# A graph layer and a mixture of experts on one core: expert tiles in banks of their own, routing rounds between expert steps, shifted lags, loops written out

## Chip, core and metric

The kernel runs on one core of one Trainium2 chip. The metric is the time of one execution on the device, in microseconds (us).

## What is computed

Cut from the reference; LN is a layer norm over the row, N = 4096 rows of 256.

```python
mask = (adj > 0)                                  # 4096 x 4096 int32, 64 MB
agg  = mask @ LN(x) / max(sum(mask, 1), 1)
x    = x + relu(concat(LN(x) @ W_self + b_self, agg @ W_nb + b_nb) @ W_comb + b_comb)
xf   = LN(x)
top2 = top_k(xf @ Wg + bg, 2); w = softmax(top2 scores)
y_e  = gelu(xf @ W1[e] + b1[e]) @ W2[e] + b2[e]   # 8 experts, 256 -> 256 -> 256
out  = x + w0 * y_first + w1 * y_second
```

## The kernel before

**Stages.** A set-up stage loads x and normalises it into two fp16 halves (`z_hi`, `z_lo`), folds the weights and makes constants. The main loop runs over 32 tiles of 128 rows. Then come 46 expert tiles (`ET`) of 256 dispatched rows each, 23 (`EH`) for each half of the rows, and a tail that adds the two weighted expert rows of every row and writes the result.

**Main loop.** Each engine has its own `main_step(t)`, and a step works on several row tiles at once by fixed lags. PE's step t sums the neighbours of tile t in two halves of 32 products (L1050, L1051), does the combined product of tile t-2 (`PZ`, through the helper line L1059), transposes tile t-1 for it (`PA`, L1094, L1097) and tile t-4 for the routing (`PT`, L1106), and makes the logits of tile t-5 (`PL`). VectorE's step t reads the sums of tile t-3 (`AGG`, L797 to L806), makes the new x of tile t-5 (`X1`), the normalised row of tile t-6 (`NORM`, L792, and its low half at L813), the masks of tile t (L739) and their transposes (L746), so it runs two steps ahead of PE. ScalarE does the other half of the masks and the fp16 copies. The order on an engine is the order in its program; semaphores do the rest.

**Expert weights.** One expert's W1 and W2 (`wst`, 512 KB) come every four steps over SP's queue, which also carries half of each tile's adjacency rows (1 MB; the other 1 MB comes over POOL's queue). `load_expert(k)` waits until VectorE has split the weights of expert k-1 (`expert_lo`, L868, at the end of VectorE's step 4k) because they share the buffer. Then `expert_max(k)` (L849) takes maxima at the end of VectorE's step 4k+2 (`EMAX` = 2), PE sums them over the partitions with one small product in the middle of its step 4k+1 (`PM` = 1, L1075), and `expert_scales(k)` follows on VectorE in step 4k+3.

**Routing.** `choose(k)` (L881 on) picks the experts of four row tiles, PE ranks them, `slots(k)` turns ranks into row numbers, and POOL dispatches the rows to DRAM. `table(h)` makes the list of expert tiles of a half.

**Expert steps.** Step t on PE transposes tile t (L1146), makes the hidden product of tile t-1 (L1159) and the output product of tile t-2 (L1174). VectorE copies the transposes (L961), evicts the output of tile t-3 (L969), makes the low half of the hidden values (L975) and the row numbers for the scatter (L982) of tile t-1. ScalarE does the Gelu (L663) and the high half (L668). Each kind of PSUM tile has two buffers: transposes in banks 2 and 3, hidden in banks 0, 1, 6 and 7, outputs in banks 4 and 5. These banks are the routing's too, so PE does steps 0 to 37 of `main_step` first, then expert steps 0 and 1, then step 38, then the rest. SP loads the rows of tile t (L436) into one of four buffers, once VectorE's row numbers of tile t-4 are made. POOL scatters the outputs (L558). Much of every engine's program stands in engine loops (`Fori`) of four steps, on PE eight in the expert stage.

Of the kernel before, what the change touches and what calls it, by code (L numbers as in the profile page):

```python
# [15 lines left out]
P = 128  # L16
Q = 32
# [5 lines left out]
def gnn_moe_kernel(nc, x, adj, W_self, b_self, W_nb, b_nb, W_comb, b_comb, Wg, bg, W1, b1, W2, b2, out):  # L23
# [34 lines left out]
    with ExitStack() as ctx:  # L58
# [16 lines left out]
        lbank, rbank = [bank[3], bank[6]], bank[7]  # L75
# [135 lines left out]
        etp16 = [b_[:, :].bitcast(F16) for b_ in tps]  # L211

# [75 lines left out]
        GATE_STEPS = NT + SLOT - B + 1  # L288

        def steps(eng, step, peel, end, total=None, tail=0):  # L290

            total = NT if total is None else total
            run(eng, step, ((peel, total // B - tail),), end)

        def run(eng, step, loops, end, n=B, done=0):

            for a, b in loops:
                for t in range(done, n * a):
                    step(t, t, t)
                with eng.Fori(a, b) as k:  # L300
                    kreg[0], unroll[0] = k, n
                    for e in range(n):
                        step(n * k + e, e, None)
                done = n * b
            for t in range(done, end):
                step(t, t, t)


        LAST_RANKS, EARLY_PE, EARLY_DVE = NT + PR - B, 2, 1
        TAB1 = 7  # L310
# [64 lines left out]
        def _(sp):  # L375
# [72 lines left out]
            PADS = range(7, 7 + E)  # L448
            PAIRS = range(EH + 7, EH + 7 + 2 * Y, 2)
# [11 lines left out]
            run(sp, load_rows, ((4, 5), (6, 7)), ET)  # L461
# [11 lines left out]
        def _(pool):  # L473
# [66 lines left out]
            for s in range(GATE_STEPS + 1):  # L540
# [6 lines left out]
                for _ in range(1 if s < NT - 2 else 2):  # L547
                    if sent < B * ((s - SLOT) // B + 1):
                        dispatch(sent)
                        sent += 1  # L550

# [10 lines left out]
            steps(pool, scatter, 1, ET, ET)  # L562
# [11 lines left out]
        def _(act):  # L574
# [39 lines left out]
            def main_step(t, u, known):  # L614
# [4 lines left out]
                if live(known, EVAC):  # L619
# [4 lines left out]
                    sc.copy(aT[:, :], etp16[0]).then_inc(s_aev, 1)  # L624
# [22 lines left out]
            steps(act, main_step, 3, NT + LOGIT, tail=1)  # L647


            act.wait_ge(s_wd, 1)  # L650
            sc.activation(wexp[:, :], wdif[:, :], ACT.Exp).then_inc(s_wx, 1)

            sc.activation(unused[:, :], m100[:, :], ACT.Gelu)

            def expert_step(t, u, known):
                if known == TAB1:
                    act.wait_ge(s_tab, 4)
                ex = act.value_load(tab[0:1, 1, at(t)], min_val=0, max_val=E - 1)
                if known is None or known >= 2:
                    act.wait_ge(s_elo, t - 1)  # L660
                for h in range(KT):
                    act.wait_ge(s_ehp, 2 * t + h + 1)
                    sc.activation(ehid[:, u % 2, h, :], hps[2 * (u % 2) + h][:, 0:TT], ACT.Gelu,  # L663
                                  bias=b1c[:, bass.ds(ex, 1), h], scale=sc1[:, bass.ds(ex, 1)]).then_inc(s_eg, 1)
                act.wait_ge(s_eg, 2 * t + 2)
                if known is None or known >= 2:
                    act.wait_ge(s_eyp, t - 1)
                sc.activation(ehl[:, u % 2, 0].rearrange("p t n -> p (t n)"), ehid[:, u % 2].rearrange("p t n -> p (t n)"),  # L668
                              ACT.Copy, scale=shs[:, bass.ds(ex, 1)]).then_inc(s_ehi, 1)

            act.wait_ge(s_tab, 2)
            act.wait_ge(s_b12, 16)
            steps(act, expert_step, 2, ET, ET)

            with act.Fori(0, NG // 2) as k:
                act.wait_ge(s_o2, B * k + B)
                for g in range(G):
                    act.dma_start(out_v[g, bass.ds(k, 1)].rearrange("o c n -> (o c) n"),
                                  x_sb[Q * g:Q * g + Q, bass.ds(B * k, B), :].rearrange("p e d -> p (e d)")).then_inc(s_out, 16)
# [10 lines left out]
        def _(dve):  # L690
# [95 lines left out]
            def main_step(t, u, known):  # L786
# [24 lines left out]
                if live(known, NORM):  # L811
                    dve.wait_ge(s_hi2, i + 1)
                    v.tensor_tensor(row16[:, at(i), D:2 * D].rearrange("p o d -> p (o d)"), xh[:, (u - NORM) % 2, :],  # L813
                                    row16[:, at(i), 0:D].rearrange("p o d -> p (o d)"), ALU.subtract).then_inc(s_lo2, 1)
# [9 lines left out]
                if live(known, 0) and known not in (0, 1):  # L824
                    masks(t, u, known)
                    mask_transpose(t, u, known)
                if u % B == EMAX % B and live(known, EMAX):
# [5 lines left out]
                if live(known, SCORE):  # L833
                    i = t - SCORE
                    dve.wait_ge(s_lgp, i + 1)
                    v.scalar_tensor_tensor(lg[:, (u - SCORE) % B, :], lbank[(u - SCORE) % 2][:, 0:E], scw[:, 3:4], bg_bc[:, :],
# [5 lines left out]
                if known in (NT - 3, NT - 2, NT - 1):  # L842
                    table(0, known - NT + 3)
# [95 lines left out]
            steps(dve, main_step, 4, NT + HOT - B + 1, tail=1)  # L939


            v.tensor_tensor(wdif[:, :], m12[:, :, 1], m12[:, :, 0], ALU.subtract).then_inc(s_wd, 1)
# [265 lines left out]
```

## Time and profile before

| | |
|---|---|
| runs | 565.80, 569.85, 572.37 us; median 569.85 |
| profiled execution | 568.3 us, of which 566.5 us are the span from the first to the last instruction |
| busy share of the span | PE 81%, VectorE (DVE) 70%, GpSimd (POOL) 53%, ScalarE (ACT) 46% |
| mean granted PE clock | 0.958 of full speed |

The engines are named as in the profile. The span is the time from the first instruction to the last; the 1.8 us beside it are outside of the program. Busy shares are means over stages that differ much: the main loop, the routing after it, the expert tiles and the tail have different limits.

### The profile page before, as it was taken

How to read it: one execution, taken by the hardware profiler on the slowest of the kernel's cores; microseconds unless marked ns; L12 is line 12 of the kernel's file. 1: busy time of each engine (PE TensorE's matmuls, PEld its weight loads, DVE VectorE, ACT ScalarE, POOL GpSimd, SP SyncE). 2: the span in 40 equal slices, each digit the busy share in tenths (PEclk: the TensorE clock that was granted, in tenths of full speed). 3: DMA queues.
4: the chain of work that ended last, by engine and by line, in shares of the span. 5: the costliest groups of instructions: out<-in, count | busy, mean ns of one | idle time of the engine just before them, and what ended most of it. 6: DMA issues, size and time to landing. Idle time of an engine off the chain costs nothing.

```text
span 566.5 us, 14800 instructions
## 1 busy us (share of the span) xinstructions
PE 458.4 (81%) x4545; PEld 402.0 (71%) x4546; DVE 398.1 (70%) x1161; ACT 260.9 (46%) x389; POOL 302.3 (53%) x319
## 2 busy tenths in 40 slices
PE   0017999899999998999999999369898999999600
PEld 0015879689899897998998989347787888778500
DVE  5627664766877787777787885756675766799736
ACT  3774452545452633553536342445564656555311
POOL 4983323242456474564574733467565666566732
PEclk9999999899999999999999999959999999999955
DMA  9966999999999999899999915525674437855487
GB/s 253 259 203 138 260 281 290 266 288 265 268 261 302 278 281 293 228 274 255 257 275 261 286 58 170 197 83 172 204 221 131 150 110 249 297 172 159 118 296 215
DMA packets 52522, 127.80 MB, mean 226 GB/s; under 512 B 9975, under 2 KB 22908, under 8 KB 51328
## 3 DMA queue, kind: packets, MB, share of 16 engines
q1 hardware_dynamic: 33216, 71.62, 46.6%
q0 software_dynamic: 16752, 50.43, 29.8%
q10 hardware_dynamic: 2512, 5.24, 3.3%
q8 instruction: 19, 0.31, 0.2%
q14 instruction: 23, 0.19, 0.1%
HBM read 98.29 MB, written 32.63 MB: 231 GB/s over the span
## 4 chain that ended last, share of the span: by engine, by line
PE 25%; DVE 24%; DMA 20%; issue 12%; ACT 8%; POOL 5%; DVEq 2%; SPq 1%; ACTq 1%; POOLq 0%
PE bank L1159 7%; DMA wst<-in_L_ffn_W_dram 7%; DMA stage<-in_adj_dram,gidx 6%; PE bank L1174 5%; DVE x_sb L1001 4%; PE bank L1050 4%; PE bank L1051 4%; DMA stage<-in_adj_dram 3%; DMA stage<-dispatched 3%; PE bank L1059 2%; DVE mask L739 2%; PE bank L1146 2%; DVE stage L975 2%; POOL z_lo L527 2%; ACT mask L592 2%
## 5 line engine op out<-in xcount | busy, mean ns | idle before, releaser
L1050 PE MATMUL bank<-z_flat,maskT 128*128 128x257 f16 x1024 | 228.4, 274 | 0.0
L1051 PE MATMUL bank<-z_lo,maskT 128*128 128x256 f16 x1024 | 228.3, 273 | 0.0
L558 POOL DMA_INDIRECT pair_out<-rows,enum x92 | 96.9, 1053 | 53.5 <-issue 51.7
L1050 PEld LDWEIGHTS bank<-z_flat,maskT 128*128 128x128 fp8e4 x1024 | 100.3, 98 | 12.3
L1051 PEld LDWEIGHTS bank<-z_lo,maskT 128*128 128x128 fp8e4 x1024 | 100.3, 98 | 11.6
L544 POOL TENSOR_TENSOR rs<-ve,mhalf 128x1 f32<-128x1 f32 x32 | 42.4, 1325 | 115.3 <-DVE ve L823 115.3
L508 POOL DMA_INDIRECT stage<-in_adj_dram,gidx x64 | 66.1, 1032 | 44.1 <-ACT mask L592 30.1
L618 ACT ACTIVATE rows<-bank,rdeg 128x256 f16<-128x256 f32 (+1 forms) x32 | 15.1, 473 | 157.3 <-DVE rdeg L799 157.3
L663 ACT ACTIVATE stage<-bank,b1c,sc 128x256 f32<-128x256 f32 x92 | 51.9, 564 | 66.2 <-PE bank L1159 44.8
L519 POOL DMA_INDIRECT dispatched<-rows,slot x64 | 64.5, 1008 | 24.0 <-issue 19.3
L1159 PE MATMUL bank<-stage,w 128*128 128x256 f16 x552 | 70.8, 279 | 4.7 <-DVE stage L961 4.5
L1174 PE MATMUL bank<-w,stage 128*128 x552 | 67.9, 273 | 1.3 <-DVE stage L975 1.3
L592 ACT ACTIVATE mask<-stage,m 128x2048 fp8e4<-128x2048 int32 x32 | 64.5, 2016 | 7.4 <-DMA stage<-in_adj_dram,gidx 7.3
L1159 PEld LDWEIGHTS bank<-stage,w 128*128 x552 | 52.3, 100 | 14.6 <-issue 7.5
L1174 PEld LDWEIGHTS bank<-w,stage 128*128 128x128 f16 x552 | 52.5, 98 | 9.6 <-issue 1.6
L1059 PE MATMUL bank<-wf,aT 128*128 128x256 f16 x384 | 48.5, 277 | 9.9 <-ACT aT L624 8.5
L1059 PEld LDWEIGHTS bank<-wf,aT 128*128 128x128 f16 x384 | 36.9, 99 | 16.7 <-ACT aT L624 10.6
L961 DVE COPY stage<-bank 128x1024 f16<-128x1024 f16 x46 | 31.8, 691 | 23.9 <-PE bank L1159 10.9
L739 DVE TENSOR_SCALAR mask<-stage 128x2048 fp8e4<-128x2048 int32 x32 | 39.2, 1226 | 9.1 <-DMA stage<-in_adj_dram 8.5
L975 DVE SCALAR_TENSOR_TENSOR stage<-stage,shs 128x512 f16<-128x512 f32 x46 | 34.4, 747 | 13.8 <-ACT stage L668 13.5
L746 DVE STREAM_TRANSPOSE maskT<-mask 128x1024 uint32<-128x1024 uint32 x32 | 39.9, 1246 | 2.9 <-ACT mask L592 1.9
L1146 PE MATMUL bank<-ident,stage 128*128 128x128 f16 x368 | 29.2, 225 | 8.2 <-issue 3.2
(157 smaller groups left out, 616.0 us busy)
## 6 DMA issues: line engine op xcount, KB each, us to landing
stage<-in_adj_dram SPq DMA_DIRECT2D x128, 256.0 KB
stage<-dispatched SPq DMA_DIRECT2D x46, 258.0 KB
dispatched<-pad SPq DMA_DIRECT2D x30, 258.0 KB, 3.4
wst<-in_L_ffn_W_dram SPq DMA_DIRECT2D x16, 256.0 KB
z_lo<-pair_out SPq DMA_DIRECT2D x4, 1024.0 KB, 6.0
maskT<-pair_out SPq DMA_DIRECT2D x4, 1024.0 KB, 7.6
out_dram<-x_sb ACTq DMA_DIRECT2D x16, 128.0 KB, 2.2
out_dram<-x_sb SPq DMA_DIRECT2D x16, 128.0 KB, 2.3
```

The source lines that it names most:

```text
L508: gp.indirect_dma_start(out=stage[:, s, b - 2, :], out_offset=None, in_=adj_q[:, :], in_offset=bass.IndirectOffsetOnAxis(ap=gidx[:, 0:1], ...
L519: gp.indirect_dma_start(out=xs_dram[:, :], out_offset=bass.IndirectOffsetOnAxis(ap=slot[:, t, c:c + 1], axis=0), in_=rows_f[:, t, :].bitca ...
L558: gp.indirect_dma_start(out=yp_dram[:, :], out_offset=bass.IndirectOffsetOnAxis(ap=enum[:, a, s:s + 1], axis=0), in_=ysb[:, a, s, :], in_o ...
L592: sc.activation(mask[:, u % 2, 2:4, :], stage[:, s], ACT.Sigmoid, bias=m100[:, 0:1], scale=200.0, saturate=False).then_inc(s_mA, 1)
L663: sc.activation(ehid[:, u % 2, h, :], hps[2 * (u % 2) + h][:, 0:TT], ACT.Gelu, bias=b1c[:, bass.ds(ex, 1), h], scale=sc1[:, bass.ds(ex, 1) ...
L739: v.tensor_scalar(mask[:, u % 2, 0:2, :], stage[:, s], 0.0, None, ALU.is_gt, saturate=False).then_inc(s_mD, 1)
L975: v.scalar_tensor_tensor(ehl[:, r, 1].rearrange("p t n -> p (t n)"), ehid[:, r].rearrange("p t n -> p (t n)"), shs[:, bass.ds(ex, 1)], ehl ...
L1050: mm(acc[u % 2][:, 0:D + 1], a, z_hi[:, i, :], start=(i == 0), stop=False)
L1051: last = mm(acc[u % 2][:, 0:D], a, z_lo[:, i, :], start=False, stop=(i == NT - 1))
L1059: last = mm(out_, lhs(xp * KT + kt), w(wp, kt), start=(first and n == 0), stop=(final and n == 3 * KT - 1))
L1159: last = mm(hps[2 * r + h][:, 0:TT], w, exT[:, r, (xp * KT + kt) * TT:(xp * KT + kt + 1) * TT], start=(n == 0), stop=(n == 3 * KT - 1))
L1174: last = mm(fold[r][:, s * H:s * H + H], ehl[:, r, xp, kt, s * P:s * P + P], w, start=(n == 0), stop=(n == 3 * KT - 1))
```

## The change

- PSUM: the experts' transposes lie in bank 0, both halves of the hidden product in bank 1, the outputs in bank 6, one buffer of each. The routing keeps banks 2 to 5 and 7; its logits have one bank.
- PE's expert step transposes tile t, makes the hidden product of t-1 and the output of t-3 (was t-2). VectorE evicts t-4 (was t-3), first in its step, and makes low half and row numbers of t-2 (was t-1). ScalarE works on t-1 and waits for both hidden halves.
- After PE's step 31 come seven rounds. A round is one routing step (32 to 38 on PE, 34 to 40 on VectorE, ScalarE and POOL) and then 1, 2, 2, 2, 2, 2, 1 expert steps. The Exp for the mixing weights moves to ScalarE's expert step 13, between two Gelu tables.
- In PE's main step the combined product moves behind the second half of the sums; the ranks' product moves to the middle. VectorE's low half of `NORM` moves behind the mask transposes.
- `EMAX` 2 to 1, `PM` 1 to 0 (the scales follow, 3 to 2), `SLOT` 13 to 12. The load of the weights keeps its place.
- The second half's pad rows are written at tiles 15 to 22 (were 7 to 14), `COMBINE` starts at step 32 (was 31).
- All `Fori` loops are written out.

```diff
-        AGG, EVAC, X1, NORM, LOGIT, SCORE, HOT, SLOT = 3, 4, 5, 6, 7, 8, 11, 13
+        AGG, EVAC, X1, NORM, LOGIT, SCORE, HOT, SLOT = 3, 4, 5, 6, 7, 8, 11, 12
         PA, PZ, PT, PL, PR = 1, 2, 4, 5, 10
-        EMAX, ESCALE, ESPLIT, PM = 2, 3, 4, 1
+        EMAX, ESCALE, ESPLIT, PM = 1, 2, 4, 0
...
-        hps = bank[0:2] + bank[6:8]
-        tps = bank[2:4]
+        aggT = bank[2][:, :].bitcast(F16)
+        etp16, ehps, eout = bank[0][:, :].bitcast(F16), bank[1], bank[6]
...
         def run(eng, step, loops, end, n=B, done=0):
-            for a, b in loops:
-                for t in range(done, n * a):
-                    step(t, t, t)
-                with eng.Fori(a, b) as k:
-                    kreg[0], unroll[0] = k, n
-                    for e in range(n):
-                        step(n * k + e, e, None)
-                done = n * b
             for t in range(done, end):
                 step(t, t, t)
+        LEAD = AGG - 1
+        ROUNDS = (range(0, 1), range(1, 3), range(3, 5), range(5, 7), range(7, 9), range(9, 11), range(11, 12))
+        EARLY, TAB1 = ROUNDS[-1].stop, 15
...
-            PADS = range(7, 7 + E)
-            PAIRS = range(EH + 7, EH + 7 + 2 * Y, 2)
+            PADS = range(EH - E, EH)
+            PAIRS = range(EH + 9, EH + 9 + 2 * Y, 2)
...
-                load_experts(dve, expert_of, (1, 3), t, u, known)
+                load_experts(dve, expert_of, (2, 4), t, u, known)
...
+                if live(known, 0):
+                    neighbours(u, 1, known == 0).then_inc(s_mm, 1)
                 if live(known, PZ):
...
-                if live(known, 0):
-                    neighbours(u, 1, known == 0).then_inc(s_mm, 1)
...
+                    if known is None or known >= 1:
+                        pe.wait_ge(s_exT, t)
...
+                    if known is None or known >= 2:
+                        pe.wait_ge(s_eg, 2 * j)
...
-            for t in range(EARLY_PE):
-                expert_step(t, t, t)
-            main_step(LAST_RANKS, LAST_RANKS, LAST_RANKS)
-            run(pe, expert_step, ((1, 5),), ET + 2, 2 * B, done=EARLY_PE)
+            for i, es in enumerate(ROUNDS):
+                main_step(NT + i, NT + i, NT + i)
+                for t in es:
+                    expert_step(t, t, t)
+            run(pe, expert_step, ((2, 5),), ET + 3, 2 * B, done=EARLY)
```

## Rows read from the trace of the kernel before

**Rows 1.** Busy time by stage: window, length, busy us (instructions) per engine, granted clock, DMA share, GB/s.

```profile
202.70:279.30 76.60, 73.83 (x766) 66.12 (x764) 59.09 (x194) 35.09 (x44) 43.77 (x40) 1.00 0.98 265
354.30:370.20 15.90, 5.92 (x85) 5.28 (x83) 11.68 (x57) 6.48 (x13) 6.54 (x8) 0.85 0.52 170
370.20:415.30 45.10, 38.38 (x358) 31.81 (x356) 29.04 (x86) 22.90 (x37) 31.75 (x32) 0.86 0.54 170
```

**Rows 2.** Chain that ended last, in order of time: start, us, what.

```profile
80.91 18.55 DMA wst<-in_L_ffn_W_dram
...
160.23 1.31 PE bank L1059 x12
169.39 1.31 PE bank L1059 x12
...
401.96 3.90 DMA stage<-dispatched
...
480.50 5.24 DMA stage<-dispatched
```

**Rows 3.** Timeline of DVE, steps 5 and 6: start, us, line, operation, idle before.

```profile
84.98 1.25 DVE L746 STREAM_TRANSPOSE maskT<-mask 128x1024 uint32<-128x1024 uint32 x1
...
99.48 1.28 DVE L849 TENSOR_REDUCE emx<-wst 128x1 bf16<-128x512 f32 x2 [4.12 <-DMA wst<-in_L_ffn_W_dram]
```

**Rows 4.** Timeline of PE, the middles of steps 4 and 5 and the beginning of step 6.

```profile
91.31 1.47 PE L1059 MATMUL bank<-wf,aT 128*128 128x256 f16 x12
...
100.88 0.18 PE L1075 MATMUL bank<-emx,ones 128*128 128x3 bf16 x1 [0.40 <-DVE emx L850]
...
110.09 0.27 PE L1050 MATMUL bank<-z_flat,maskT 128*128 128x257 f16 x1
```

**Rows 5.** Timeline of DVE, steps 22 to 24.

```profile
241.37 0.14 DVE L797 TENSOR_SCALAR sdeg<-bank 128x1 f32<-128x1 f32 x1
...
244.18 0.42 DVE L813 TENSOR_TENSOR rows<-xh,rows 128x256 f32 x1 [0.87 <-ACT rows L634]
...
248.02 1.24 DVE L849 TENSOR_REDUCE emx<-wst 128x1 bf16<-128x512 f32 x2
...
249.91 0.16 DVE L797 TENSOR_SCALAR sdeg<-bank 128x1 f32<-128x1 f32 x1
...
262.13 0.41 DVE L792 TENSOR_SCALAR xh<-x_sb,mv,rs 128x256 f32 x1 [0.56 <-issue]
...
269.20 1.38 DVE L868 SCALAR_TENSOR_TENSOR w<-wst,s,w 128x512 f32 x2
```

**Rows 6.** Timeline of SP's queue, VectorE's step 20: issues of adjacency rows and weights.

```profile
230.14 1.72 SPq L385 DMA_DIRECT2D stage<-in_adj_dram  x4
232.72 0.90 SPq L391 DMA_DIRECT2D wst<-in_L_ffn_W_dram  x2
```

**Rows 7.** Timeline of PE, expert tiles 23 to 25, around the end of a loop pass.

```profile
452.32 0.61 PE L1146 MATMUL bank<-ident,stage 128*128 128x128 f16 x8
...
456.16 0.62 PE L1146 MATMUL bank<-ident,stage 128*128 128x128 f16 x8 [0.61 <-issue]
...
459.24 0.61 PE L1146 MATMUL bank<-ident,stage 128*128 128x128 f16 x8
```

**Rows 8.** Timeline of PE, transposes of the last expert tile.

```profile
525.52 0.61 PE L1146 MATMUL bank<-ident,stage 128*128 128x128 f16 x8
```

**Rows 9.** Timeline of DVE, one expert tile's low half, row numbers, copy and eviction.

```profile
453.52 0.22 DVE L982 SCALAR_TENSOR_TENSOR enum<-stage,texp 128x2 int32<-128x2 int32 x1
453.91 0.69 DVE L961 COPY stage<-bank 128x1024 f16<-128x1024 f16 x1 [0.17 <-issue]
454.52 0.74 DVE L969 SCALAR_TENSOR_TENSOR rows<-bank,sc,z_flat 128x512 f32<-128x512 f32 x1
```

**Rows 10.** Timeline of SP, the load of the rows of expert tile 25.

```profile
454.54 0.34 SPq L436 DMA_DIRECT2D stage<-dispatched  x1
```

**Rows 11.** Timeline of ACT, the Gelu of one expert tile.

```profile
453.75 1.20 ACT L663 ACTIVATE stage<-bank,b1c,sc 128x256 f32<-128x256 f32 x2 [1.03 <-DVE stage L975]
```

**Rows 12.** Timeline of ACT ahead of the expert tiles.

```profile
369.99 1.28 ACT L651 ACT_TABLE_LOAD   x1
```

**Rows 13.** Waits: engine, line, waited for; us in total, times, longest us.

```profile
DVE emx L849 <- DMA wst<-in_L_ffn_W_dram: 6.0, 2, 4.1
```

More of the change, by code:

```diff
@@ L459, in load_pairs @@
                 sp.dma_start(yin[k % Y].rearrange("p e k n -> p (e k n)"), yp_v[k]).then_inc(s_yl[k % Y], 16)
-            run(sp, load_rows, ((4, 5), (6, 7)), ET)
+            for t in range(ET):
+                load_rows(t, t, t)
             for k in range(NG // 2, NG):
@@ L539, in _, with main_step @@
             sent = 0
-            for s in range(GATE_STEPS + 1):
+            def main_step(s, tiles):
+                nonlocal sent
                 if 0 <= s - X1 < NT:
@@ L560, in scatter @@
                         in_=ysb[:, a, s, :], in_offset=None, bounds_check=2 * N - 1, oob_is_err=False).then_inc(s_ysc[a], 16)
-            steps(pool, scatter, 1, ET, ET)
+            LAST, done = 4, 0
+            for i, es in enumerate(ROUNDS):
+                main_step(NT + LEAD + i, 0 if i < 2 else 1)
+                for t in range(done, es.stop - LAST):
+                    scatter(t, t, t)
+                    done = t + 1
+                    if sent < B * ((NT + LEAD + i - SLOT) // B + 1):
+                        dispatch(sent)
+                        sent += 1
+            while sent < NT:
+                dispatch(sent)
+                sent += 1
+                scatter(done, done, done)
+                done += 1
+            run(pool, scatter, ((3, ET // B),), ET, done=done)
             for k in range(NG // 2, NG):
@@ L665, in expert_step @@
[L665 to L669, printed above, removed]
+                if known == MIX:
+                    act.wait_ge(s_wd, 1)
+                    sc.activation(wexp[:, :], wdif[:, :], ACT.Exp).then_inc(s_wx, 1)
+                    sc.activation(unused[:, :], m100[:, :], ACT.Gelu)
@@ L671, in _ @@
+            MIX = EARLY + 1
+            steps(act, main_step, 3, NT + LEAD)
+            sc.activation(unused[:, :], m100[:, :], ACT.Gelu)
             act.wait_ge(s_tab, 2)
             act.wait_ge(s_b12, 16)
-            steps(act, expert_step, 2, ET, ET)
-            with act.Fori(0, NG // 2) as k:
+            for i, es in enumerate(ROUNDS):
+                main_step(NT + LEAD + i, NT + LEAD + i, NT + LEAD + i)
+                for t in es:
+                    expert_step(t, t, t)
+            run(act, expert_step, ((4, ET // B),), ET + 1, done=EARLY)
@@ L1069, in main_step @@
                     neighbours(u, 0, known == 0)
+                if u % B == PR % B and live(known, PR):
+                    k = div(t, u, known, PR, B)
+                    pe.wait_ge(s_both, k + 1)
+                    pe.wait_ge(s_es, min(k + 3, E))
+                    mm(rbank[:, 0:B * E], upper[:, :], both[:, :, :].rearrange("p b e -> p (b e)"), start=True, stop=False)
+                    mm(rbank[:, 0:B * E], ones[:, :], base[:, 0:B, :].rearrange("p b e -> p (b e)"), start=False, stop=True)
+                    mm(tbank, ones[:, :], base[:, B, :], start=True, stop=True).then_inc(s_rkp, 1)
                 if u % B == PM and live(known, PM):
```

184 lines of the change are left out of this document (85 added, 99 removed).

## The prediction

> **What bounds the kernel now.** I read the windows by stage first. In the main loop PE is busy for 73.83 of 76.60 us at the full clock, VectorE for 59.09, and the DMA engines for 0.98 of the time [rows 1], so three resources are near their ends at once and the question there is what waits for what. The stage behind it is the opposite: for 15.90 us after the sums of tile 31 PE does 5.92 us of work, VectorE 11.68, and the clock falls [rows 1]. These are the last routing steps, a chain from engine to engine with nothing beside it. Then the chain that ended last: it runs over the load of the expert weights early (18.55 us from issue to use), over PE's combined product once a step in the main loop (160.23 and 169.39, so a step takes 9.16 us and four take 36.6), and over row loads in the expert stage (3.90 and 5.24 us where PE waited) [rows 2]. Last the timelines of VectorE, PE and SP around these places, to see how late each of them can be.
>
> **What the change can win.** The rounds put expert steps into the hole. From 354.3, where the sums end, to the end of the window that holds the tiles 0 to 11 at 415.3, before takes 61.0 us [rows 1]. PE's own work for this is 5.9 us of routing and 12 tiles. A tile takes 3.08 us (456.16 to 459.24) [rows 7], but the first ones lack their output product, so some 34 us; 40 us in sum. VectorE has 11.68 us in the hole, some 4.5 us of choosing and slots for the last four tiles, and for each tile a copy (0.69), a low half and row numbers (some 0.9) and, later, an eviction (0.74) [rows 9]: 20 us for this stretch, 37 in sum. If all of it overlapped, 41 us. It won't: in each of the first four rounds a row passes from VectorE to ScalarE, back, to PE and to ScalarE again before PE may go on to its tile, and all engines go through routing and tile in program order. I put 2 us of waiting on each of these four and 2 on each of the two rounds in which VectorE chooses, 53 us. Gain 8 us, bounds 0 (the chain takes as long as now) and 20 (41 us).
>
> PE's waits for the combined product go, since it now has half a step more. Their end gives PE's own rate, 36.6 us for four steps. The written-out loops take away the step between passes: tile 23 to tile 24 takes 3.84 us instead of 3.08, with 0.61 marked as issue [rows 7]; four passes on PE in the expert stage, 3.0 us. The Trainium skill (Runtime: NRT & Kernel Launch, Instruction fetch mechanics) says that a taken branch breaks the sequential prefetch and that full unrolling is preferred; this row agrees, and no run here shows yet whether straight code streams in as easily while adjacency loads fill the DMA engines. I cost the fetch at nothing.
>
> **What it costs in the main loop.** The maxima of the expert weights are asked for one VectorE step earlier, and their sum on PE one PE step earlier, but the load isn't issued earlier: it starts when VectorE has split the expert before, at the end of its step 4k. The cover was two VectorE steps; now it is one. On expert 1 that decides at once. The mask transposes of step 5 are done at 86.23, the weights are there at 99.48 [rows 3]. Now VectorE stands there for 13 us, and PE, which in before asks for the maxima in the middle of step 5 and gets them at 100.88, asks in the middle of step 4, at 91.31 [rows 4]. It waits until about 100.2. Products behind the sums take some 2.2 us of a step (the combined one 1.31 [rows 2]), so half of the sums is (9.16 - 2.2) / 2 = 3.5. Second half of step 4, products, step 5: step 6 begins at 115, in before at 110.09 [rows 4].
>
> From then on there is a loop over the weights: split, load, maxima, three VectorE steps, split. Its parts: load L; maxima 1.3 us, from 248.02 to 249.3 [rows 5]; from there to the end of the next split at 270.6, 21.2 us [rows 5], which holds a step with scales and choice and most of one more; one plain step, which is the 8.54 us between the degrees at 241.37 and 249.91 less the maxima, 7.2 [rows 5]. The low half of `NORM`, moved behind the transposes, no longer waits 0.87 us for ScalarE [rows 5]. Only 0.4 of it is won, since the transposes then wait for ScalarE's half of the masks: 1.2 us for three steps. The 0.56 us wait behind the choice [rows 5] may go with the loop. Sum 1.3 + 21.2 + 7.2 - 1.2 - 0.6 = 27.9 with the maxima. L isn't shown where nobody waits. The weights are issued 2.6 us behind the next adjacency half on the same queue [rows 6]; 1.05 MB of that, as much on POOL's queue and 0.52 MB of weights at 265 GB/s [rows 1] are 9.9 us, to which comes the landing and from which comes the head start: an estimate between 8.6 and 14, and 18.55 early on, when dummy rows are written too. I take 11. Then four steps take 38.9 us on VectorE against 36.6 on PE, so PE waits 2.3 us in the middle of each fourth step.
>
> Main loop: maxima of expert 1 at 100.2, of expert 2 after 37 (no choice yet), five loops of 38.9, and 33.2 from the middle of step 28 to the end of step 31 (3.5 + 2.2 + 3 x 9.16): 364.9 against 354.3, and 1.5 for slower loads while dummies are written. Loss 12 us. Bounds: L = 8.6 leaves PE's rate, 100.2 + 6 x 36.6 + 33.2 = 353.0, a gain of 1.3; L = 13.5 gives a loss of 25.
>
> **What it costs in the expert stage.** PE has work enough: transposes and two products are 3.08 us. With one hidden bank the next hidden product needs both Gelus: 1.47 us of product, handover, 1.20 us of Gelu [rows 11], handover, about 2.9. So the single banks alone cost nothing, by 0.2 us. The Trainium skill (Trainium Kernel Development and Optimization, Best Practices) says to double-buffer for performance, which speaks against this; a kernel on its page TensorE: Matmul & The Clock Gate (HAM oscillation) gained nothing from a second PSUM buffer. By the first rule every tile would cost some tenths more, by the second nothing.
>
> The rows are another matter. SP loads tile t+4 when the row numbers of tile t are made. In before they are made at 453.74 for tile 21, 1.4 us after the transposes of tile 23 began, and the load goes out at 454.54 [rows 7, 9, 10]. After the change they are made one VectorE step later: eviction, copy (start some 1.15 us behind PE's transposes, 0.61 each), low half, numbers are 2.6 us behind the transposes of tile 23. So 2.6 + 0.8 + load must fit in two tiles. The least load that PE waited for took 3.90 us, one beside a pair read 5.24 [rows 2]; tile 25 shows at most 4.7 (454.54 to 459.24) [rows 7, 10]. I take 3.0 in quiet stretches, (2.6 + 0.8 + 3.0) / 2 = 3.2 per tile, and 3.90 for the eight tiles with pad writes and the four with pair reads, 3.65. While the combining runs, VectorE sets 3.4. From the transposes of tile 12 to those of tile 45, 33 tiles: 12 x 3.65 + 10 x 3.41 + 11 x 3.2 = 113.1 us. The Exp between two Gelu tables puts two loads of 1.28 us [rows 12] and two small operations, 3.0 us, into ScalarE's slack of 1.1: 1.9. POOL still has four tiles to dispatch between scatters after the last round, and the scatter buffers run out: 3. Sum 118.0, against 110.2 in before (415.3 to 525.52) [rows 1, 8]: 7.8 lost, the loop passes' 3.0 already in it. Bounds: 4 gained (loads under 2.7 us, nothing from POOL), 15 lost (all loads 3.90 or more).
>
> The pipeline is one step deeper: 1.5 us at its end (0 to 3.3). The tail's adds and writes stay.
>
> **Sum.** Against the profiled execution: 568.3 + 12 - 8 + 7.8 + 1.5 = 581.6. The median of the runs is 1.55 above the profiled one, so 583.
>
> **Rivals.** (1) Faster: the weights land before they are asked for. For it speaks that VectorE's delay thins out the DMA traffic behind which they queue, and that VectorE waits for them only twice in all now [rows 13]; the point is L = 8.6. Then the main loop gives 1.3, the rounds 14 (47 us), tiles and drain lose 5: 558, 559.5 as a median. (2) About the same: L is near 10, so the loop costs 5, the rounds give 10, tiles and drain cost 5: 570. (3) Slower still: every row load takes 3.90 us, the tiles cost 15 and L = 12.5 costs 19.6: 598. For it speaks that the two places where the chain names loads are longer than that. (4) The rounds don't do what they say: every handover waits for a tile on some engine, and the twelve tiles take 61 us as before: 591.
>
> **How the numbers follow.** Forecast 0.48 (574 to 592 by itself), rival 1 0.18, rival 2 0.17, rival 3 0.12, rival 4 0.05. A measurement here tells about 1% from no change. Faster by over 1% (under 564) is rival 1, 0.18; within 1% rival 2, 0.17; slower the rest, 0.65. The range takes in rival 2, most of rival 3 and the upper part of rival 1: 559 to 600.
>
> **What would show it.** In the profile after: VectorE idle before the maxima for the weights, some 13 us once and 2 to 4 us each time after (now 6.0 us in all [rows 13]); PE waiting at the small product of the maxima (L1075 now), some 9 us and then about 2 each; no wait of PE for the copied aggregate; the sums of tile 31 ending near 365; no hole behind them, and tile 12's transposes near 418; PE waiting for dispatched rows in tiles 16 to 23 and around the pair reads. If the sums end before 355, the step on the weights is wrong and the result is a gain. If PE goes through tiles 16 to 30 at 3.08, the step on the rows is wrong.

## The result

The changed kernel takes 597.56 us (median of 10 runs, 590.24 to 603.72), the kernel before 569.67 beside it: ratio 1.0485, 95% interval 1.0436 to 1.0535. In a second measurement it was 596.46 against 573.36, ratio 1.0395 (1.0335 to 1.0454). The forecast was 583.0 with the range 559 to 600. The direction is right and the time lies in the range, but the kernel lost 28 us (23 in the second measurement) where 13 were forecast.

Some executions of these kernels are disturbed and some per cent longer; the ratios leave them out (so they differ a little from the ratios of the medians), and since the first profile of the changed kernel fell on one, the rows here are those of the second: 593.73 us, span 591.9, mean granted PE clock 0.953 where before had 0.958.

Windows by stage of the changed kernel, with the columns of [rows 1]:

```profile
53.00:372.40 319.40, 299.76 (x2965) 265.77 (x2963) 223.41 (x705) 134.98 (x168) 145.75 (x133) 0.97 0.93 247
372.40:391.00 18.60, 10.45 (x127) 8.68 (x124) 13.14 (x57) 7.84 (x14) 2.10 (x5) 0.97 0.23 79
391.00:429.90 38.90, 31.31 (x299) 26.39 (x298) 23.82 (x70) 16.21 (x29) 24.59 (x24) 0.93 0.42 123
429.90:552.10 122.20, 106.94 (x1059) 92.12 (x1058) 85.61 (x172) 60.39 (x103) 81.50 (x74) 0.97 0.60 186
```

The windows are cut by PE's timeline where the terms of the forecast end: at the end of its step 31 (the products behind the last sums are in it), at the transposes of tile 12 and at those of tile 45. By these stages:

| stage, us | before | forecast | after |
|---|---|---|---|
| to the end of step 31 | 354.3 | 366.3 | 372.4 |
| last routing, tiles 0 to 11 | 61.0 | 53 | 57.5 |
| tiles 12 to 45 | 110.2 | 118.0 | 122.2 |
| the rest | 41.0 | 42.5 | 39.8 |
| span | 566.5 | 579.8 | 591.9 |

So 6.1 us too little were put on the main loop, 4.5 on the rounds, 4.2 on the tiles, and 2.7 too many on the end. The main loop alone lost 18.1, against a gain of 3.5 in the stretch that the rounds were made for.

**The weights.** The chain that ended last now goes through every load of the expert weights (start, us, what), where in before it had the first of these at 18.55 [rows 2] and only one more:

```profile
80.93 18.16 DMA wst<-in_L_ffn_W_dram
...
125.14 12.54 DMA wst<-in_L_ffn_W_dram
...
166.95 12.78 DMA wst<-in_L_ffn_W_dram
...
209.38 9.30 DMA wst<-in_L_ffn_W_dram
...
246.59 10.58 DMA wst<-in_L_ffn_W_dram
...
284.90 10.27 DMA wst<-in_L_ffn_W_dram
...
322.86 10.98 DMA wst<-in_L_ffn_W_dram
```

Seven loads, one for each expert whose buffer has to be given back first; the last six have a mean of 11.1. The list of waits of VectorE and then of PE (waited for: us in total, times, longest):

```profile
DVE emx L865 <- DMA wst<-in_L_ffn_W_dram: 35.2, 7, 11.7
...
DVE enum L996 <- DMA pair_out<-rows,enum: 6.5, 3, 4.0
...
PE bank L1074 <- DVE lg L852: 11.3, 6, 3.5
PE bank L1159 <- DMA stage<-dispatched: 9.1, 9, 2.1
PE bank L1099 <- DVE emx L866: 8.4, 2, 5.6
PE bank L1130 <- DVE rows L841: 6.0, 3, 3.4
...
PE bank L1159 <- DVE padrow L953: 4.6, 1, 4.6
```

VectorE's first row was 6.0 us in 2 waits [rows 13]. PE's third row is the wait that was forecast (the sum of the maxima), but it happens at the first two experts only. The first row of PE is another wait: the logits' product.

PE in steps 4, 7 and 27 (timeline, the sums left out):

```profile
100.52 0.19 PE L1099 MATMUL bank<-emx,ones 128*128 128x3 bf16 x1 [5.63 <-DVE emx L866]
...
139.32 0.29 PE L1074 MATMUL bank<-wg_s,xT 128*128 128x8 f16 x6 [2.90 <-DVE lg L852]
...
335.49 0.29 PE L1074 MATMUL bank<-wg_s,xT 128*128 128x8 f16 x6 [1.79 <-DVE lg L852]
```

VectorE beside the second of these:

```profile
137.70 1.28 DVE L865 TENSOR_REDUCE emx<-wst 128x1 bf16<-128x512 f32 x2 [5.20 <-DMA wst<-in_L_ffn_W_dram]
...
138.96 0.22 DVE L852 SCALAR_TENSOR_TENSOR lg<-bank,scw,bg_bc 128x8 f32<-128x8 f32 x1
```

VectorE reads the logits' bank behind the maxima, in the same step. The change gave the logits one bank, so PE may not write the next logits until that read is done, and stands at the end of its step 4k-1, half a step ahead of the place where it would have asked for the maxima.

**The tiles.** From the transposes of tile 14 to those of tile 15 PE takes 9.3 us, where a tile takes 3.1; it stands for 4.58 of them. PE's timeline there:

```profile
436.42 0.61 PE L1159 MATMUL bank<-ident,stage 128*128 128x128 f16 x8
...
445.69 1.01 PE L1159 MATMUL bank<-ident,stage 128*128 128x128 f16 x8 [4.58 <-DVE padrow L953]
```

What PE waits for stands behind something else on VectorE:

```profile
444.04 0.22 DVE L996 SCALAR_TENSOR_TENSOR enum<-stage,texp 128x2 int32<-128x2 int32 x1 [3.98 <-DMA pair_out<-rows,enum]
...
444.73 0.16 DVE L953 TENSOR_TENSOR padrow<-cntt,region 128x8 int32<-128x8 f32 x1
```

And that stands behind POOL's queue, which had four dispatches ahead of the scatters in question:

```profile
433.44 0.96 POOL L511 DMA_INDIRECT dispatched<-rows,slot  x1 [0.30 <-issue]
...
437.24 0.96 POOL L511 DMA_INDIRECT dispatched<-rows,slot  x1 [0.30 <-issue]
438.51 0.99 POOL L555 DMA_INDIRECT pair_out<-rows,enum  x1 [0.30 <-issue]
```

POOL spends 5.1 us on four dispatches (433.44 to 438.51) before the next two scatters. The chain names the second of these, issued at 439.81 and landed 4.21 us later, at 444.02; then come row numbers, table, pad rows, and only then PE.

**The rounds.** ScalarE, VectorE and PE around the routing step of the fourth round, three timelines. ScalarE's fp16 copies for the routing come behind the Gelus of the tiles of the round before:

```profile
398.02 0.72 ACT L678 ACTIVATE stage<-stage,shs 128x512 f16<-128x512 f32 x1 [0.31 <-PE bank L1074]
398.65 0.56 ACT L642 COPY xT<-bank 128x512 f16<-128x512 f16 x1
399.12 0.40 ACT L646 CAST rows<-xh 128x256 f16<-128x256 f32 x1
```

```profile
399.55 0.42 DVE L841 TENSOR_TENSOR rows<-xh,rows 128x256 f16<-128x256 f32 x1 [2.07 <-ACT rows L646]
```

```profile
400.12 0.58 PE L1130 MATMUL bank<-ident,rows 128*128 128x128 f16 x4 [2.28 <-DVE rows L841]
...
401.03 1.01 PE L1159 MATMUL bank<-ident,stage 128*128 128x128 f16 x8 [0.19 <-issue]
```

PE has done its steps of the tiles 3 and 4 and stands for 2.28 us until the row has come from VectorE over ScalarE and back. From the transposes of tile 3 (389.99) to those of tile 5 (401.03) a round takes 11.0 us; two tiles by themselves are 6.2. Beside the 2.28 us of standing this holds the routing step itself (0.9) and slow work behind the stop of 3.35 us before it: the mean granted clock is 0.81 from 390 to 401. It is the longest round. The other rounds of two tiles take 9.2, 9.7, 6.2 and 9.0 us.

### The profile page after: what moved, and what is told of

The parts are those of the page before. It is cut to its first block, busy times and chain, and to the rows that moved or that the text cites. A ratio compares the mean times of both kernels' runs of the same rounds, so it can differ in the third digit from the quotient of the medians.

```text
span 604.4 us, 13854 instructions
## 1 busy us (share of the span) xinstructions
PE 473.0 (78%) x4545; PEld 410.3 (68%) x4545; DVE 397.7 (66%) x1160; ACT 257.3 (43%) x390; POOL 308.0 (51%) x319
## 3 DMA queue, kind: packets, MB, share of 16 engines
q1 hardware_dynamic: 33216, 71.62, 44.8%
## 4 chain that ended last, share of the span: by engine, by line
PE 40%; DMA 24%; DVE 15%; issue 7%; ACT 6%; POOL 3%; SPq 1%; DVEq 1%; ACTq 1%; POOLq 0%
PE bank L1074 16%; DMA wst<-in_L_ffn_W_dram 15%; PE bank L1065 10%; PE bank L1066 10%; DMA stage<-dispatched 4%; ACT mask L604 3%; DVE x_sb L1015 3%; PE bank L1159 2%; DVE maskT L762 2%; DMA pair_out<-rows,enum 2%; POOL z_lo L519 2%; DVE w L884 2%; DMA x_sb<-in_x_dram 1%; DVE emx L865 1%; DVE stage L989 1%
## 5 line engine op out<-in xcount | busy, mean ns | idle before, releaser
L1065 PE MATMUL bank<-z_flat,maskT 128*128 128x257 f16 x1024 | 237.5, 281 | 0.0
L1066 PE MATMUL bank<-z_lo,maskT 128*128 128x256 f16 x1024 | 237.2, 280 | 0.0
L555 POOL DMA_INDIRECT pair_out<-rows,enum x92 | 101.3, 1101 | 60.0 <-issue 59.0
L1065 PEld LDWEIGHTS bank<-z_flat,maskT 128*128 128x128 fp8e4 x1024 | 102.9, 101 | 14.8
L630 ACT ACTIVATE rows<-bank,rdeg 128x256 f16<-128x256 f32 x32 | 15.1, 473 | 179.6 <-DVE rdeg L815 179.6
L673 ACT ACTIVATE stage<-bank,b1c,sc 128x256 f32<-128x256 f32 x92 | 46.9, 559 | 80.0 <-PE bank L1074 68.3
L1074 PE MATMUL bank<-w,stage 128*128 x552 | 70.5, 279 | 6.5 <-DVE rows L978 6.2
L1074 PE MATMUL bank<-stage,w 128*128 128x256 f16 x552 | 73.9, 288 | 1.4 <-ACT stage L673 1.3
L978 DVE SCALAR_TENSOR_TENSOR rows<-bank,sc,z_flat 128x512 f32<-128x512 f32 x46 | 34.5, 751 | 42.4 <-PE bank L1074 35.0
L678 ACT ACTIVATE stage<-stage,shs 128x512 f16<-128x512 f32 x46 | 33.2, 722 | 21.7 <-PE bank L1074 21.3
```

The lines of the kernel that those rows point to most:

```text
L555: gp.indirect_dma_start(out=yp_dram[:, :], out_offset=bass.IndirectOffsetOnAxis(ap=enum[:, a, s:s + 1], axis=0), in_=ysb[:, a, s, :], in_o ...
L673: sc.activation(ehid[:, r, h, :], ehps[:, h * TT:h * TT + TT], ACT.Gelu, bias=b1c[:, bass.ds(ex, 1), h], scale=sc1[:, bass.ds(ex, 1)]).the ...
L1065: mm(acc[u % 2][:, 0:D + 1], a, z_hi[:, i, :], start=(i == 0), stop=False)
L1066: last = mm(acc[u % 2][:, 0:D], a, z_lo[:, i, :], start=False, stop=(i == NT - 1))
L1074: last = mm(out_, lhs(xp * KT + kt), w(wp, kt), start=(first and n == 0), stop=(final and n == 3 * KT - 1))
```

## The experiments

All timed beside the kernel before on the same chip. Ratios are to that kernel.

| kernel | median us | before us | ratio (95%) |
|---|---|---|---|
| after_again | 596.46 | 573.36 | 1.0395 (1.0335 to 1.0454) |
| lags_back | 574.89 | 573.36 | 1.0035 (1.0003 to 1.0066) |
| two_logit_banks | 597.02 | 573.36 | 1.0344 (1.0287 to 1.0401) |
| lags_and_banks | 573.69 | 573.36 | 1.0026 (0.9983 to 1.0068) |
| before_shifted | 609.08 | 572.74 | 1.0604 (1.0518 to 1.069) |
| rounds_apart | 572.89 | 572.74 | 0.9932 (0.9881 to 0.9983) |
| rows_early | 566.27 | 572.74 | 0.9852 (0.9766 to 0.9938) |
| rows_early_table_late | 564.53 | 572.74 | 0.9838 (0.9763 to 0.9913) |
| before_no_loops | 569.63 | 571.04 | 0.983 (0.975 to 0.991) |
| all_and_apart | 565.89 | 571.04 | 0.9895 (0.9862 to 0.9929) |
| no_loops_again | 565.87 | 573.81 | 0.9898 (0.9856 to 0.994) |
| no_loops_products_behind | 563.92 | 573.81 | 0.9806 (0.971 to 0.9902) |

Where a stage is given below without a row, it is read from PE's timeline, cut as in the table of the result.

**The change once more.**

> The changed kernel once more, for a profile and a ratio beside the others. Every theory expects the ratio already measured, 1.04 to 1.055 against before, some 596 us. Of interest is where the time sits: the sums of tile 31 ending near 375 us in the span, tile 12's transposes some 60 us later, the last tile's some 122 us after that.

Measured: 596.46; its rows are those above.

**Only the lags of the weights back.**

```diff
-        EMAX, ESCALE, ESPLIT, PM = 1, 2, 4, 0
+        EMAX, ESCALE, ESPLIT, PM = 2, 3, 4, 1
```

> The changed kernel with EMAX, ESCALE and PM back at 2, 3 and 1. Theory A (the loop over the expert weights on VectorE holds the main loop: load 11 us or more, maxima, three steps, next split): the maxima are asked for a step later again, VectorE's wait for the weights falls from some 41 us to under 12, the sums of tile 31 end 18 to 26 us earlier, and the kernel takes 570 to 580 us. Rival B (PE is held by the one bank of the logits, which VectorE reads late for whatever reason): under half of it comes back, 585 to 592. Rival C (the loss lies in the rounds and the tiles behind them): no more than 5 us come back.

Measured: 574.89, 21.6 us under the changed kernel. The waits of VectorE and PE:

```profile
DVE emx L865 <- DMA wst<-in_L_ffn_W_dram: 7.9, 3, 3.0
...
PE bank L1159 <- DMA stage<-dispatched: 8.1, 7, 2.6
...
PE bank L1074 <- DVE lg L852: 5.6, 4, 3.0
PE bank L1159 <- DVE padrow L953: 4.5, 1, 4.5
```

The wait for the weights falls from 35.2 to 7.9 us and step 31 ends at 354.1 instead of 372.4, where before ended it. The tiles keep their waits (8.1 for rows, 4.5 for pad rows): this edit touches the main loop alone.

**The lags of the weights alone, in the kernel before.**

```diff
-        EMAX, ESCALE, ESPLIT, PM = 2, 3, 4, 1
+        EMAX, ESCALE, ESPLIT, PM = 1, 2, 4, 0
```

> The kernel before with one line changed: EMAX, ESCALE and PM one step earlier, as in the changed kernel. Theory A: that alone costs what it gives back when undone, 16 to 24 us, 586 to 594, a ratio of 1.028 to 1.042; VectorE waits 35 to 45 us for the weights. Rival D (the shift only hurts together with the combined product behind the sums, the low half moved and the loops written out): under 6 us.

Measured: 609.08, a loss of 36 us, more than the whole change. The waits in VectorE's main loop and of PE:

```profile
DVE emx L849 <- DMA wst<-in_L_ffn_W_dram: 45.9, 7, 13.7
```

```profile
PE bank L1059 <- ACT aT L624: 16.0, 9, 2.7
PE bank L1075 <- DVE emx L850: 11.2, 2, 8.5
PE bank L1075 <- DVE slot L912: 11.0, 5, 5.5
```

So the lags by themselves make the loop, in seven waits again. That it costs more here has two visible reasons, both places where the change eases the shift: with `PM` = 0 the sum of the maxima also waits for `slots`, 11.0 us, which the change asks for a step earlier (`SLOT` 12), and the combined product in the middle of PE's step waits for the copied aggregate, 16.0 us (8.5 in the kernel before), where the changed kernel has no such wait in its main loop. How the 14 us divide between them was not tried.

**Two banks for the logits, the lags as changed.**

```diff
-        lbank, rbank = bank[3], bank[7]
+        lbank, rbank = [bank[6] if j % 2 and j < 27 else bank[3] for j in range(32)], bank[7]
...
-                    pe.wait_ge(s_lg, j)
+                    pe.wait_ge(s_lg, j if j >= 27 else j - 1)
```

> The changed kernel with two banks for the logits in turn up to tile 26 (bank 6 is the experts' only later), so PE waits for VectorE's reading of the logits of two tiles before instead of one. Theory A: VectorE's own loop of 39 to 40 us for four steps stays, and PE only stands later in its step: 3 to 7 us come back, 590 to 594. Rival B: the wait of PE for the logits was the coupling, without it the main loop runs at PE's 36.6 us for four steps, and 18 to 26 us come back.

Measured: 597.02, no gain, where both theories expected some. The wait for the logits is gone, and PE stops at the next two places instead:

```profile
PE bank L1099 <- DVE emx L866: 17.3, 5, 7.2
...
PE bank L1130 <- DVE rows L841: 11.4, 7, 3.4
```

VectorE waits for the weights for 44.8 us instead of 35.2. PE's wait at the logits was slack of the loop, not what holds it. In the changed kernel the chain that ended last still runs over PE's sums for part of each loop; in this one it runs from 230 to 345 us over VectorE, ScalarE's copies and masks and the loads, without PE, and PE stands wherever it first needs VectorE.

**Both: lags back and two logit banks.**

> Both edits at once, lags back and two logits banks. Theory A: little beyond the lags alone, 568 to 578, with the sums of tile 31 ending within 3 us of before or up to 5 ahead of it, since PE no longer waits for the copied aggregate. Rival B: as two banks alone. What is left over 569.7 is then the rounds and the expert tiles.

Measured: 573.69, the same as before and as lags_back within the intervals. In its profile step 31 ends at 351.0, 3.3 us ahead of before. That is not more than single profiles differ: the next four kernels have the same main loop, and step 31 ends in them at 353.2, 359.8, 351.0 and 354.8. What took the place of the waits for the weights is VectorE's wait for adjacency rows, in this kernel and then in before:

```profile
DVE mask L755 <- DMA stage<-in_adj_dram: 20.7, 11, 3.8
```

```profile
DVE mask L739 <- DMA stage<-in_adj_dram: 8.5, 5, 3.7
```

Its other stages are 57.5 us for the rounds and 120.1 for the tiles 12 to 45. This is the base for the next four: the change without its damage to the main loop, and it gains nothing.

**Routing first, then the tiles, on that base.**

```diff
-        ROUNDS = (range(0, 1), range(1, 3), range(3, 5), range(5, 7), range(7, 9), range(9, 11), range(11, 12))
+        ROUNDS = (range(0, 0), range(0, 0), range(0, 0), range(0, 0), range(0, 0), range(0, 0), range(0, 12))
```

> The kernel with lags back and two logits banks (573.7 us), with all seven routing steps first and the twelve tiles behind them, nothing else changed. Theory E (handovers between the engines eat what the rounds fill): routing alone takes some 16 us with little beside it, the twelve tiles then run at 3.1 to 3.5 each, and the sum is 54 to 60 us against the 57.5 that the rounds take: within 4 us of 573.7. Rival F (the rounds bring the 8 us of the prediction or more): 580 or above.

Measured: 572.89, ratio 0.9932, where the base with rounds has 1.0026 (measured at another time, beside its own runs of the kernel before). By the medians it is 1.000. Taking the rounds away costs nothing. In its profile the stretch to tile 12 takes 62.4 us where the rounds took 57.5, and the tiles behind it 117.1 instead of 120.1. The two ways are compared once more below, where the tiles have their rows in time.

**Row numbers one VectorE step earlier, on the same base.** They are made for tile t-1 again, in eight buffers, so that they needn't wait for the scatter four tiles back.

```diff
-        enum = sb("enum", [P, 4, 2], I32)
+        enum = sb("enum", [P, 8, 2], I32)
...
+                if live(known, 1, ET):
+                    j, a = t - 1, (t - 1) % R
+                    if j >= 2 * R:
+                        dve.wait_ge(s_ysc[a], 32 * (j // R - 1))
+                    v.scalar_tensor_tensor(enum[:, j % (2 * R), :], erow32[:, a, :, D + 1], texp[:, at(j)], erow32[:, a, :, D],
+                                           ALU.not_equal, ALU.add).then_inc(s_idc, 1)
```

> Lags back and two logits banks as before (573.7 us), and the row numbers for the scatter made one step earlier, for tile t-1 as in the kernel before, with eight buffers for them instead of four so that they need not wait for the scatter of four tiles back. Theory G (the row numbers come late, so SP loads the next rows late and PE waits for them): PE's 9 to 12 us of waiting for dispatched rows fall under 5, the row numbers no longer wait for the scatter (6.3 us now), 33 tiles from 12 to 45 take 110 to 114 us instead of 120: 563 to 569. Rival H (loads wait for pad writes and pair reads, whenever they are issued): under 3 us.

Measured: 566.27, ratio 0.9852. The tiles 12 to 45 take 112.3 us instead of 120.1, and PE waits for rows

```profile
PE bank L1159 <- DMA stage<-dispatched: 3.2, 4, 1.9
```

instead of 9.1 us in 9 waits. VectorE has no wait for scatters at the row numbers in this kernel, and PE's wait for pad rows, 2.9 us in the base, is gone with it: this shows that the table stood behind those row numbers. What the earlier step and what the eight buffers give was not tried one by one.

**And the second half's table later.** In the changed kernel the engines ask for the table at tile 15; here at tile 20.

```diff
-        EARLY, TAB1 = ROUNDS[-1].stop, 15
+        EARLY, TAB1 = ROUNDS[-1].stop, 20
```

> The one before, and the wait for the second half's list of tiles (needed from tile 23 on) moved from expert step 15 to step 20 on PE, VectorE and ScalarE. In the changed kernel PE stands 4.6 us at step 15 for that list. Theory: 2 to 4 us better than without, 560 to 566. Rival: the wait only moves to the rows of that tile, no difference.

Measured: 564.53, ratio 0.9838; in time it can't be told from rows_early. The wait for pad rows was gone there already, and in both kernels PE still waits for the rows of tile 16, 1.9 us there and 2.6 here. Windows by stage of this kernel:

```profile
351.00:411.50 60.50, 44.48 (x426) 36.63 (x423) 37.06 (x128) 24.03 (x43) 27.29 (x28) 0.89 0.35 108
411.50:523.20 111.70, 105.78 (x1058) 91.38 (x1056) 84.44 (x171) 60.31 (x103) 80.39 (x74) 0.98 0.65 201
```

**All repairs, routing first.**

> The changed kernel with lags back, two logit banks, row numbers a step earlier, pad-row table at tile 20, and the seven routing steps all ahead of the expert tiles. If the rounds bring nothing even when the tiles have their rows in time: 562 to 566 us, ratio 0.980 to 0.988, the same as the kernel with rounds (0.984). If the rounds were held back in the other comparison only by the late rows, and give some us here: 567 to 572, ratio 0.990 to 1.000. If the rounds cost time: under 561.

Measured: 565.89, ratio 0.9895; its interval overlaps that of the kernel with rounds. Its windows:

```profile
354.80:412.40 57.60, 41.14 (x425) 35.55 (x423) 37.36 (x128) 24.45 (x43) 30.26 (x31) 0.85 0.39 124
412.40:524.50 112.10, 104.58 (x1059) 90.25 (x1058) 84.69 (x171) 60.40 (x103) 76.93 (x70) 1.00 0.63 195
```

With all routing ahead of the tiles the stretch to tile 12 takes 57.6 us, with rounds 60.5 here and 57.5 in lags_and_banks. Both stretches together take 172.2 us with rounds and 169.7 without, in before 61.0 + 110.2 = 171.2. Before still has its loops; the same kernel with them written out (no_loops_again, below) takes 61.0 + 107.7 = 168.7. The new arrangement of the experts, repaired, is worth nothing that can be seen. What it still loses on the tiles lies in tiles 12 to 17, behind the rounds: 24.6 us in rows_early_table_late, 24.0 here, 18.4 in no_loops_again.

**Only the loops written out, in the kernel before.** The loop branch of `run` is taken out; the steps are the same.

> The kernel before with all its engine loops written out and nothing else changed: the same order, lags and banks. Theory A (the written-out loops cost nothing and give back the step between passes; the rest of the gain that the kernel with the lags back and two logit banks showed in the main loop, where its sums end at 348.9 against 353.6 us, comes from the moved combined product): four passes on PE in the expert stage, 0.75 us each, and seven in the main loop, of which a few tenths each on PE: 564 to 568 us, ratio 0.990 to 0.997, sums of tile 31 ending near 351. Theory B (straight code doesn't stream in for free while adjacency loads fill the DMA engines): 572 to 580, ratio 1.005 to 1.02, steps of PE longer than 9.2 us with issue as the reason. Theory C (all of the main loop's gain is that of the loops): the sums end at 349 and the whole is 560 to 564.

Measured: 569.63, ratio 0.983, but its six runs went from 559.44 to 573.77 and by the medians the ratio is 0.9975, so it was measured again:

> The kernel before with its loops written out, timed once more, because its runs scattered (559 to 574 us) and few of them could be compared. If written-out loops are worth the steps between passes (3.8 us in the tiles of the first look): 560 to 567 us, ratio 0.983 to 0.995. If the first look's waits for expert weights and adjacency rows (steps 9, 10 and 18 took 13 to 17 us) belong to the written-out code: 570 to 575, ratio near 1.00.

Measured: 565.87, ratio 0.9898 (12 runs), so written-out loops are not slower; the long waits for weights and adjacency rows in the first profile, of an execution of 573.77 us, are not their price. The tiles 12 to 45 take 107.7 us instead of 110.2.

**The loops written out and the moved products, in the kernel before.** On PE the combined product goes behind the second half of the sums, on VectorE the low half of `NORM` behind the mask transposes.

```diff
+                if live(known, 0):
+                    neighbours(u, 1, known == 0).then_inc(s_mm, 1)
                 if live(known, PZ):
...
-                if live(known, 0):
-                    neighbours(u, 1, known == 0).then_inc(s_mm, 1)
```

> The kernel before with its loops written out, and of the change's main step only the combined product behind the second half of the sums and the low half behind the mask transposes; lags, banks, routing and expert tiles as before. Theory A (the moved product takes PE's waits for the copied aggregate away and is the main loop's gain of about 5 us in the kernel with lags back and two banks): sums of tile 31 end near 349 instead of 353.6, tiles 12 to 45 take 106 us, 555 to 561 us in all, ratio 0.972 to 0.985, the shortest of all kernels here. Theory B (the main loop ends with VectorE and the DMA engines, PE's order decides nothing): the same as the other kernel of this pair.

Measured: 563.92, ratio 0.9806. PE's wait for the copied aggregate in the main loop, first without and then with the move:

```profile
PE bank L1051 <- ACT aT L616: 8.7, 4, 3.7
```

```profile
PE bank L1051 <- ACT aT L616: 0.8, 1, 0.8
```

But the move makes another wait in the main loop, which the kernel without it doesn't have: PE's transposes for the routing wait for VectorE's low half, which now stands behind the mask transposes.

```profile
PE bank L1098 <- DVE rows L817: 6.8, 4, 2.4
```

The sums of tile 31 end at 351.2 instead of 356.6, less early than the 349 that was expected, and the two profiles of the kernel with loops written out differ by as much (362.4 and 356.6). The two intervals overlap too. So the trace shows which wait the move takes away and which it brings; what it is worth isn't settled. This kernel has the lowest ratio of all, and it beats both kernels; it has none of the new banks, rounds or lags. The 564.53 us of rows_early_table_late can't be told from it.

## Why the prediction was half right

The direction and the places were right, the size was not. By the stages the forecast loss was 13.3 us and the measured one 25.4. Three terms of the sum were too small: the main loop (a loss of 12 forecast, 18.1 measured), the rounds (a gain of 8, measured 3.5) and the tiles (7.8, measured 12.0). The end was 2.7 too dear. That the median still lies in the range, 2.4 us under its top, is luck of a range that is 41 us wide. Rival 3 names nearly this time, 598, but its mechanism is not what happened: it takes L as 12.5, where 11.1 was measured, and every row load as 3.90, where the quiet tiles took 3.1 us without a wait.

**The main loop: the mechanism was right, the size too small.** The loop over the weights (split, load, maxima, three VectorE steps) is there, and its terms hold. L was taken as 11, and the last six loads have a mean of 11.1. Between the maxima of one expert and the next the forecast had 37 and then five times 38.9 us; measured by VectorE's timeline were 38.6 and then 42.1, 38.9, 38.5, 38.0 and 38.7. The maxima were done at 100.5 for expert 1 (forecast 100.2) and at 335.2 for expert 7 (331.7). lags_back and before_shifted show it from both sides: the lags cost 21.6 us in the changed kernel and 36 in the one before, and the wait for the weights goes with them. Two steps of the sum failed:

- "PE waits 2.3 us in the middle of each fourth step": it stops half a step earlier, at the logits, because of a bank that the change took away and that the prediction costed nowhere. From the maxima of expert 7 to the end of step 31 it then takes 37.2 us instead of 33.2, 4.0 more; the late maxima of expert 7 are 3.5 more, and 1.5 had been allowed, which makes the 6.0. But the stop at the logits can't be had back by itself: with two logit banks PE stops elsewhere and the time stays.
- One loop, from expert 2 to 3, took 3.2 us more than forecast. Its load was 12.78, which is 1.8 of this. In the same stretch PE did half of the sums of step 8 at a lower clock. Granted clock in the stretches behind the stops at steps 4 and 8, and in the second half of step 8 (columns as in [rows 1]):

```profile
100.60:107.10 6.50, 6.50 (x35) 4.65 (x36) 5.77 (x18) 3.58 (x4) 3.12 (x3) 0.55 0.41 108
139.50:144.80 5.30, 5.30 (x40) 4.08 (x37) 4.21 (x10) 4.07 (x5) 2.17 (x2) 0.68 0.54 175
144.80:148.40 3.60, 3.60 (x36) 3.22 (x33) 2.47 (x15) 0.00 (x0) 1.28 (x2) 1.00 1.03 224
```

After 5.63 us of standing the half of step 4 takes 6.50 us at 0.55, close to the lower level of 1.2 GHz, where it needs 3.6 at 2.4 GHz. The prediction priced each wait and not the slow sums behind it: 2.9 us here, 1.7 at step 8. What of this reaches the end was not isolated.

**The combined product: right about its wait.** In the main loop PE has no wait for the copied aggregate left, in the change as in no_loops_products_behind. What the prediction left out is the low half of `NORM`, moved with it: where the weights don't hold the loop, PE waits for that instead (6.8 us where the other wait was 8.7), and VectorE waits longer for adjacency rows. No gain in time is shown.

**The rounds: too hopeful.** 57.5 us instead of 53. PE's work was sized right: 41 us forecast, and 10.45 + 31.31 = 41.8 measured. The step that was mis-sized is the waiting, "2 us of waiting on each of these four" and on two more, 12 in all: PE stands for 15.7 us. The largest part, 6.0 us in three waits, is for routing rows, because ScalarE does the next routing copies only behind the round's Gelus; so the timelines say. Routing first doesn't end the waiting: PE then waits 4.0 and 4.3 us for these rows (all_and_apart, rounds_apart), and 6.3 us in both for `base`, which the ranks need. Nor can the 3.5 us that the stretch gained be called the rounds' own: with all routing first it takes 57.6 (all_and_apart) or 62.4 (rounds_apart, whose tiles are then 3.0 shorter), and neither is slower as a whole than its partner with rounds. So of the rivals the fourth, rounds that don't do what they say, comes nearest; where the 3.5 us come from was not settled.

**The tiles: right where rows were the question.** Tiles 16 to 23 were forecast at 3.65 us each and took 3.6 (451.4 to 476.6); the quiet ones to tile 30, forecast at 3.2, took 3.1, which is PE's own rate, without a wait for rows: there the load was put too long. From there to tile 45 it was 53.8 against 51.9. In rows_early, with the row numbers earlier, the stage from tile 12 on is 7.8 us shorter. The largest miss, 3.4, lies in tiles 12 to 16. "POOL still has four tiles to dispatch between scatters" was the right place, but the 3 us for it left out that VectorE's table stands behind the row numbers that wait, and PE behind the table: 9.3 us for one tile, 6.2 over its rate. The two table loads of ScalarE were there (1.28 us each, from 434.08), in the shadow of this. In these quiet tiles the single hidden bank cost nothing, as forecast: before took 3.1 us per tile too. The Trainium skill (Trainium Kernel Development and Optimization, Best Practices) asks for double buffers to overlap DMA with compute; that doesn't speak of PSUM banks, so it was no argument against single ones. The quiet tiles show no price for one bank, and the logits' single bank shows a wait of 11.3 us which two_logit_banks removes without a gain. A wait at a single buffer isn't a cost by itself.

**The loops: nearly right.** 3.0 us were forecast for the tiles; 110.2 to 107.7 are 2.5. The Trainium skill (Runtime: NRT & Kernel Launch, Instruction fetch mechanics) prefers full unrolling; the kernel with nothing else changed agrees, with 0.9898 (0.9856 to 0.994) in its longer measurement, and no cost of fetching the straight code was seen in its time.

**The end: 2.7 us too many.** The deeper pipeline was to cost 1.5 and the rest was 1.2 shorter than before, 39.8 against 41.0.

## What to carry to other kernels

Moving a consumer ahead costs nothing only if its load can move too: here the buffer was given back at the same place as before, so one step less of cover turned a hidden load of 11 us into a loop over the engine that frees the buffer and waits for the load. Work out such a loop as a sum (release, load, use, release), compare it with the period of the engine that bounds, and then ask at which earlier place other engines will notice. And before two chains are woven together by program order, look at which engine does both: the copies of one chain queue behind the work of the other, and the hole that is filled in one place opens in the next.

## What the runs showed of the hardware that was not expected

- A load of 0.5 MB of weights took 9.3 to 12.8 us from issue to use in the changed kernel, and 18.2 (18.55 in before) for the first one in the main loop.
- A PE that has stood for 5.63 us did its next 6.50 us of work at a mean granted clock of 0.55, so PE paid for this wait about one and a half times. What of it reaches the end was not isolated.
- Writing the engine loops out made the whole kernel about 1% faster, more than the 2.5 us that its tile stage shows; the rest wasn't located.
